# Moving the low-half subtraction of every second attention head from GpSimd to VectorE

## What was changed

For units of layer 0 with an even number (the even head of a pair, 256 of the 576), the subtraction that makes the low half is issued on DVE; for the others (256 odd heads and 64 units of layer 1) it stays on POOL. In DVE's program it stands two slots behind the unit's row maximum: after the maximum and bias of the unit of that slot and what there is of residuals, casts and group norm steps, and before the reciprocal of the sums and the evacuation of the second products. The semaphore of the low halves becomes two, one for each engine, and the transposes and exponentials wait on the one that their unit belongs to.

```diff
--- before.py
+++ after.py
@@ -180,6 +180,13 @@
 EVAC_NO = numbers("pv0", "nm1", "pv1", "gn")
 PV0_NO = numbers("pv0")
 PV1_NO = numbers("pv1")
+
+
+LO_DVE_NO, LO_POOL_NO = {}, {}
+for _slot, _k in UNIT_NO.items():
+    _layer, _u = unit_at(*_slot)
+    _mine = LO_DVE_NO if _layer == 0 and _u % 2 == 0 else LO_POOL_NO
+    _mine[_k] = len(_mine)
 
 UNIT_SLOT = {}
 for _slot in UNIT_NO:
@@ -565,7 +572,7 @@
 
         scores_done, neg_max_done, bias_done = sem("scores_done"), sem("neg_max_done"), sem("bias_done")
         exp_done, inv_done = sem("exp_done"), sem("inv_done")
-        hi_done, lo_done = sem("hi_done"), sem("lo_done")
+        hi_done, lo_dve, lo_pool = sem("hi_done"), sem("lo_dve"), sem("lo_pool")
         turned = [sem(f"turned_{i}") for i in range(BOTH_SLOTS)]
 
         piece_done, staged, evacuated = sem("piece_done"), sem("staged"), sem("evacuated")
@@ -577,6 +584,13 @@
         gn_in, gn_chain = sem("gn_in"), sem("gn_chain")
         pool_chain, z_coef = sem("pool_chain"), sem("z_coef")
         z32_done, z_hi, z_lo = sem("z32_done"), sem("z_hi"), sem("z_lo")
+
+        def wait_lo(engine, k):
+
+            if k in LO_DVE_NO:
+                engine.wait_ge(lo_dve, LO_DVE_NO[k] + 1)
+            else:
+                engine.wait_ge(lo_pool, LO_POOL_NO[k] + 1)
 
         def bank(piece):
             return work[:, PIECE_NO[piece] % 2, :]
@@ -633,7 +647,7 @@
                         dst, before = probs_t1[:, n % RING1], (1, b, u - RING1)
                         if u < RING1:
                             before = (1, b - 1, u - RING1 + TT)
-                    sp.wait_ge(lo_done, k + 1)
+                    wait_lo(sp, k)
                     if before in UNIT_SLOT:
                         sp.wait_ge(piece_done, consumer_no(unit_no(*before)) + 1)
                     sp.dma_start_transpose(dst.rearrange("p s j t -> p (s j) t"), probs_both[k % BOTH_SLOTS])\
@@ -906,7 +920,7 @@
                     col = row_cols(0, u // 2).start + u % 2 if layer == 0 else row_cols(1, u).start
                     act.wait_ge(bias_done, k + 1)
                     if k >= P32_SLOTS:
-                        act.wait_ge(lo_done, k - P32_SLOTS + 1)
+                        wait_lo(act, k - P32_SLOTS)
                     nc.scalar.activation(probs32[k % P32_SLOTS],
                                          scores[:, k % BANKS0, :, :].rearrange("p a t -> p (a t)"), ACT.Exp,
                                          bias=exp_bias[:, k % BANKS0:k % BANKS0 + 1],
@@ -986,6 +1000,11 @@
                     dve.wait_ge(neg_max_done, k + 1)
                     v.tensor_scalar(exp_bias[:, k % BANKS0:k % BANKS0 + 1], neg_max[:, k % BANKS0:k % BANKS0 + 1],
                                     exp_scale[:, layer:layer + 1], LN_PSC, ALU.mult, ALU.add).then_inc(bias_done, 1)
+
+                def split_lo(k):
+                    dve.wait_ge(hi_done, k + 1)
+                    v.tensor_tensor(probs_lo[k % BOTH_SLOTS], probs32[k % P32_SLOTS], probs_hi[k % BOTH_SLOTS],
+                                    ALU.subtract).then_inc(lo_dve, 1)
 
                 def invert_sums(k, layer, u):
                     dve.wait_ge(exp_done, k + 1)
@@ -1115,6 +1134,8 @@
                         if s == GN0_SCALES:
                             norm_scales(0, b + 1)
                     back = earlier(b, s, 2)
+                    if UNIT_NO.get(back) in LO_DVE_NO:
+                        split_lo(UNIT_NO[back])
                     if back in UNIT_NO:
                         layer, u = unit_at(*back)
                         if layer == 1 or u % 2 == 1:
@@ -1142,7 +1163,7 @@
                 def split_lo(k):
                     pool.wait_ge(hi_done, k + 1)
                     g.tensor_tensor(probs_lo[k % BOTH_SLOTS], probs32[k % P32_SLOTS], probs_hi[k % BOTH_SLOTS],
-                                    ALU.subtract).then_inc(lo_done, 1)
+                                    ALU.subtract).then_inc(lo_pool, 1)
 
                 def lo_of_stage(piece):
                     pool.wait_ge(stg_hi, STAGE_NO[piece] + 1)
@@ -1181,7 +1202,7 @@
                          .then_inc(z_lo, 1)
 
                 for b, s in ALL_SLOTS:
-                    if earlier(b, s, 2) in UNIT_NO:
+                    if UNIT_NO.get(earlier(b, s, 2)) in LO_POOL_NO:
                         split_lo(UNIT_NO[earlier(b, s, 2)])
                     for piece in PIECES_AT[(b, s)]:
                         if piece[0] == "pv0":
```

## What the kernel has to compute

```python
def layer0(x):                                   # (8, 512, 32, 32), T = 1024
    xn = group_norm(x, norm_w, norm_b)           # 32 groups
    qkv = einsum('oc,bct->bot', qkv_w, xn) + qkv_b
    q, k, v = split(qkv.reshape(8 * 8, 3 * 64, T), 3, axis=1)
    w = softmax(einsum('bct,bcs->bts', q * scale, k * scale), axis=-1)
    h = einsum('bts,bcs->bct', w, v).reshape(8, 512, T)
    return x + einsum('oc,bct->bot', proj_w, h) + proj_b

def layer1(x):                                   # 1x1 convolutions, one head
    hn = group_norm(x, gn_gamma, gn_beta)
    q, k, v = conv1x1(hn, q_w, q_b), conv1x1(hn, k_w, k_b), conv1x1(hn, v_w, v_b)
    attn = softmax(einsum('bci,bcj->bij', q, k) * c ** -0.5, axis=-1)
    return x + conv1x1(einsum('bcj,bij->bci', v, attn), proj_w, proj_b)
```

## The kernel as it stood

| | before |
|---|---|
| median of 3 runs | 2954.6 us (2954.17 to 2959.98) |
| the profiled execution | 2957.6 us, its span 2955.8 us |
| granted TensorE clock, mean | 0.952 |
| PE busy | 2670.0 us (90%) |
| DVE busy | 1435.6 us (49%) |
| ACT busy | 1818.0 us (62%) |
| POOL busy | 1861.4 us (63%) |

### One profiled run, no edit

The page is one execution under the profiler, slowest core; times in us unless marked ns, Lnnn a source line. Parts: engine busy times, 40 slices in busy tenths (PEclk is TensorE's granted clock), DMA queues, the critical chain, the costliest instruction groups (busy, mean ns, idle before and its releaser), DMA issues.

```text
span 2955.8 us, 61604 instructions
## 1 busy us (share of the span) xinstructions
PE 2670.0 (90%) x25344; PEld 1678.9 (57%) x25344; DVE 1435.6 (49%) x2976; ACT 1818.0 (62%) x2576; POOL 1861.4 (63%) x1300
## 2 busy tenths in 40 slices
PE   8477699998999999998999989999999989999698
PEld 5345454665556655566546655566546655567346
DVE  4255454446634555346544465345544466345403
ACT  1286677457765767556775577656774577656431
POOL 0277768557775668657684678656695577755431
PEclk7599899999999999999999999999999999999799
DMA  5189897679866887778976797768876788568513
GB/s 189 57 155 203 156 180 150 136 144 190 158 143 142 171 163 155 143 146 172 167 143 151 146 175 147 155 143 166 178 152 136 142 189 158 122 127 149 107 29 72
DMA packets 1332376, 436.50 MB, mean 148 GB/s; under 512 B 1252608, under 2 KB 1301888, under 8 KB 1328640
## 3 DMA queue, kind: packets, MB, share of 16 engines
q1 hardware_dynamic: 1332096, 432.56, 73.3%
HBM read 107.40 MB, written 23.07 MB: 44 GB/s over the span
## 4 chain that ended last, share of the span: by engine, by line
PE 68%; POOL 11%; ACT 5%; DVE 5%; issue 4%; DMA 3%; POOLq 0%; ACTq 0%; DVEq 0%; SPq 0%
PE work L729 37%; PE work L805 11%; PE scores L729 10%; PE scores L758 8%; POOL probs_hl L1144 6%; DMA probs_t<-probs_hl 3%; PE work L780 3%; ACT probs L910 2%; DVE small L982 2%; POOL x_z L1180 1%; POOL nat L1149 1%; ACT probs_hl L920 1%; ACT staging L936 1%; POOL att_u L1149 1%; POOL att_u L1155 1%
## 5 line engine op out<-in xcount | busy, mean ns | idle before, releaser
L1144 POOL TENSOR_TENSOR probs_hl<-probs,probs_hl 128x1024 f16<-128x1024 f32 x576 | 1231.5, 2146 | 160.9 <-ACT probs_hl L920 160.2
L982 DVE TENSOR_REDUCE small<-scores 128x1 f32<-128x1024 f32 x576 | 701.0, 1217 | 764.8 <-PE scores L758 422.8
L910 ACT ACTIVATE probs<-scores,small 128x1024 f32<-128x1024 f32 x576 | 687.8, 1194 | 619.6 <-DVE small L987 616.4
L920 ACT ACTIVATE probs_hl<-probs 128x1024 f16<-128x1024 f32 x576 | 603.3, 1047 | 36.1 <-DMA probs_t<-probs_hl 30.1
L758 PE MATMUL scores<-nat 64*128 64x512 f16 x3072 | 382.1, 382 | 78.0 <-ACT probs L910 75.2
L1155 POOL TENSOR_TENSOR att_u<-pv_staging,att_u 128x256 f16<-128x256 f32 (+1 forms) x171 | 91.9, 548 | 559.2 <-DVE pv_staging L1011 559.1
L805 PE MATMUL work<-probs_t,nat 128*64 128x256 f16 x6144 | 377.3, 282 | 46.0 <-DMA probs_t<-probs_hl 46.0
L729 PE MATMUL work<-probs_t,att_u 128*128 128x128 f16 x6144 | 373.5, 225 | 50.2 <-ACT staging L936 27.0
L729 PEld LDWEIGHTS work<-probs_t,att_u 128*128 128x128 f16 x6144 | 366.5, 101 | 54.9 <-ACT staging L936 30.3
L805 PEld LDWEIGHTS work<-probs_t,nat 128*64 128x64 f16 x6144 | 353.8, 114 | 50.5 <-issue 49.4
L729 PE MATMUL work<-z,wqkv_pair 128*128 128x512 f16 x1536 | 354.3, 383 | 12.8 <-issue 9.9
(11 more groups left out here) (111 smaller groups left out, 2368.5 us busy)
## 6 DMA issues: line engine op xcount, KB each, us to landing
wide<-w_wide SPq DMA_DIRECT2D x24, 1024.0 KB, 5.9
xin_g<-x SPq DMA_DIRECT2D x16, 1024.0 KB, 6.6
wqkv_pair<-w_pairs SPq DMA_DIRECT2D x32, 512.0 KB, 4.8
x_z<-x SPq DMA_DIRECT2D x16, 1024.0 KB, 6.1
y<-x_z SPq DMA_DIRECT2D x32, 512.0 KB, 3.7
z_staging<-x SPq DMA_DIRECT2D x56, 256.0 KB, 3.7
probs_t<-probs_hl SPq DMA_TRANSPOSE x576, 4.6
wqkv_pair<-w_pairs SPq DMA_DIRECT2D x32, 256.0 KB, 4.0
```

The lines of the kernel that those rows point to most:

```text
L910: nc.scalar.activation(probs32[k % P32_SLOTS], scores[:, k % BANKS0, :, :].rearrange("p a t -> p (a t)"), ACT.Exp, bias=exp_bias[:, k % BA ...
L920: nc.scalar.activation(probs_hi[k % BOTH_SLOTS], probs32[k % P32_SLOTS], ACT.Copy).then_inc(hi_done, 1)
L982: v.tensor_reduce(neg_max[:, k % BANKS0:k % BANKS0 + 1], scores[:, k % BANKS0, :, :], AX.XY, ALU.max, negate=True).then_inc(neg_max_done, 1)
L1144: g.tensor_tensor(probs_lo[k % BOTH_SLOTS], probs32[k % P32_SLOTS], probs_hi[k % BOTH_SLOTS], ALU.subtract).then_inc(lo_done, 1)
```

## Measured

The edit cost 0.73% of the run time.

| | before | changed |
|---|---|---|
| median | 2957.3 us (2954.17 to 2960.88, 4 runs) | 2976.5 us (2974.92 to 2980.87, 4 runs) |
| ratio to before, 95% interval | | 1.0073 [1.005, 1.0097] |
| the profiled execution | 2957.6 us, span 2955.8 us | 2975.7 us, span 2973.8 us |
| PE busy; idle (span less busy) | 2670.0; 285.8 us | 2665.4; 308.4 us |
| DVE, POOL busy | 1435.6, 1861.4 us | 1771.2, 1398.6 us |

The account below looks back on a forecast made before the run. TensorE was taken to bound the kernel, busy 90% of the span. 50 us of its waits recovered, less 20 us more waiting for exponentials and staging, gave net 30 us less: 2925 us, 2885 to 2968 in eight cases of ten.

Parts of the forecast that it names:

- TensorE bounds the kernel, and only its standing still matters: TensorE's matmuls are busy for 90% of the span; the change can only recover or add time in which TensorE stands still.
- Relief of POOL gives back 50 us: TensorE's waits for layer 1's normalised input, staged pieces, ACT's staging and transposes, 122 us, give 40% back, 50 us.
- DVE's casts, which were to get shorter: Casts on DVE, 412 ns at best and about 900 at the median, looked blocked by POOL and would get shorter.
- The size of the instruction on DVE: Each of 256 subtractions takes about 1.2 us on DVE plus about 0.5 us of blocking by POOL; DVE near 1.85 ms.
- A held DVE delays the second exponential: Subtractions between row maxima on DVE delay a pair's second exponential by up to 1.7 us, mostly hidden; 20 us charged.
- the sum: 50 us back from TensorE's waits against 20 us more waiting for exponentials and staging: net 30 us less, 2925 us.
- the waits that would shrink: TensorE's waits for normalised input, staged piece, ACT's staging and transposes (46.0 us): 122 us, 40% expected back.
- The way to the other side: DVE and POOL subtractions block each other, over 3 us each on DVE, row maxima late: about 2985 us; slower 0.24.

## Looking back

### Why the prediction was wrong

The prediction was 30 us less (2925 us); the kernel became 0.73% slower (interval 0.5% to 0.97%), 2976.5 us beside 2957.3.

**The main cause.** The low halves of the even heads come late while DVE is also held for longer, and the two together cost more than the 0.9% that POOL's relief gives. Each engine works through its program in order, and on DVE the subtraction stands behind evacuations and maxima that wait for TensorE's matmuls. In one stretch of the trace the high half was ready at 1386.85 us and DVE subtracted at 1395.95 us, after 5.58 us of idling for matmuls that the subtraction doesn't need. The transposes are issued in the order of the units, so those of the odd heads were late as well: from the start of the high half to the issue of the transpose 6.55 us became 8.13 us for even heads, and 6.47 us became 7.51 us for odd heads, on average. TensorE's wait for transposes rose from 46.0 to 61.2 us.

Four kernels, all with POOL's subtraction for the even heads gone or cut to 64 of 1024 columns, part the two losses. Where POOL delivers, the hold is a reduction of 1.21 us on DVE that nobody waits for; where DVE delivers, it is the length of its subtraction, 64 columns or 1024. Each field has the ratio to the kernel before, as it ran beside that kernel, and TensorE's wait for transposes:

| | DVE not held, or for 0.42 us on average | DVE held for 1.2 us or more |
|---|---|---|
| POOL delivers the low halves | 0.9909; 42.2 us | 0.9966; 39.8 us |
| DVE delivers those of even heads | 0.9941; 50.8 us | 1.0073; 61.2 us |

With a reduction of 1.21 us in place of the long subtraction, which isn't blocked by POOL, the last field is 1.0084; 58.7 us. Late delivery costs 0.3% without the hold and 1.1%, about 32 us, with it; the hold costs 0.6% with POOL delivering and 1.3% with DVE delivering. Neither is the larger loss by itself: about 0.8% of the 1.7% comes only where both are there. With the hold in place, delivery by DVE raised TensorE's idle time by 25.8 us (282.6 to 308.4), and 21.4 us of that are waits for transposes.

**TensorE bounds the kernel, and only its standing still matters.** Right for this change. Its idle time rose by 22.6 us and the span by 18.0 us. It was 90% busy both times.

**Relief of POOL gives back 50 us (40% of 122 us of waits for staging, normalised inputs, staged pieces and transposes).** Right in kind, wrong in size. With POOL's subtraction for the even heads cut to 64 columns and nothing given to DVE, the ratio was 0.9909 [0.9893, 0.9926], 27 us. The wait for ACT's staging was 27.8 us both before and then, so relief of POOL did not shorten it. The one for transposes fell only from 46.0 to 42.2 us. In the changed kernel DVE's load took part of the rest away: TensorE's wait for layer 1's normalised input, 28.5 us before, was gone with POOL relieved alone (17.4 us of it turned into time without a releaser), but stood at 24.5 us in the changed kernel, and at 24.5 us with DVE held, POOL relieved or not. DVE's casts, which were to get shorter, hardly did: medians of 899 and 918 ns for the two layers before, 880 and 916 ns in the changed kernel (906 and 524 ns with POOL relieved alone).

**The size of the instruction on DVE, 1.2 us and about 0.5 us of blocking.** Nearly right: 1216 ns at the median and 1477 on average, so 0.26 us of blocking. DVE was busy for 1771 us, where 1850 were forecast.

**A held DVE delays the second exponential, for 20 us.** Right, and in size too, as long as POOL delivers: with a reduction of 1.21 us at that place, POOL making all low halves, the time was 1.0071 [1.0051, 1.0091] of before, 21 us. TensorE's wait for exponentials rose from 75.2 to 83.9 us and that for staging from 27.8 to 35.2 us. POOL's relief and this loss add up: multiplied they give 0.998, and together in one kernel they gave 0.9966. With these two terms alone the kernel would have become a little faster. With DVE delivering, the hold costs 1.3% (0.9941 to 1.0073).

**The failed step** is that the sum had no term for when the low half is delivered. It looked at what the subtraction delays behind it on DVE and not at what delays the subtraction. From the end of an even head's high half to the start of its low half it took 2.04 us on average with POOL, and 4.81 us with DVE, by the two traces. The transposes were put among the waits that would shrink, and they grew from 46.0 to 61.2 us. With the relief at its measured 27 us and the 20 us charged for DVE, the sum would still have come out 7 us faster; the kernel was 19 us slower.

**The way to the other side, subtractions of DVE and POOL blocking each other.** The sign came out on that side, but not by that mechanism. Blocking shows in the durations: DVE's subtraction took up to 3133 ns with 1205 at the least, and POOL's mean rose from 2146 to 2267 ns. The Trainium skill says so (SBUF — State Buffer, "Who interferes with whom"): a DVE instruction with two inputs in SBUF contends with a GpSimd instruction that reads SBUF. The trace agrees, and it agrees on the other half of the rule, that one with a single SBUF input does not, outside the modes that use two ports: with a reduction in place of the subtraction (the low halves of the even heads left out), DVE took 1211 ns on average and 1222 at most, and POOL 2137 on average. But that kernel took 1.0084 [1.0063, 1.0105] of before, no less than the changed one. Blocking explains none of the loss that these runs can resolve.

**What stays open.** With a subtraction of 64 columns on DVE (420 ns) at the same late place, the transposes were late nearly as much (7.58 us from the start of the high half for even heads), and yet TensorE waited 10.4 us less for them (50.8 beside 61.2 us). Held maxima and late transposes worsen each other; how, is not shown. Perhaps both use up the same lead of the units over the products that need them. Subtracting ahead of the maximum took back 0.5% (1.0024 [1.0011, 1.0037]). There TensorE waited 32.2 us for transposes but 100.5 us for exponentials, while DVE stood 214.4 us in wait for high halves with the maximum behind them. The same place with the 1.21 us reduction in place of the subtraction, POOL delivering, cost 0.35% [0.2%, 0.51%], half of the 0.71% behind the maximum. So either place on DVE has its price, and neither kernel is as fast as the one before.

### What to carry to other kernels

Work that moves from one engine to another takes on everything that stands ahead of it in the new engine's program, above all waits for other engines. Before moving it, read in the timeline when its input is ready and when the new engine gets to that place, not only whether that engine has idle time: DVE was 49% busy, and the subtraction still began 2.8 us later on average. Then ask which queue issues the next step: an in-order queue of transfers makes everything behind the late one late. And price relief and load apart, by cutting the work short on the old engine and by adding a dummy on the new one; here 0.9909 and 1.0071, and 0.9966 with both in one kernel, left 1.1% for something third. Such prices need not add up: late delivery cost 0.3% where DVE was held for 0.42 us and 1.1% where DVE was held by the full instruction.

### What the runs showed of the hardware

That blocking between DVE and POOL can be plain in the durations and absent from the time was not expected: 256 subtractions took 68 us more on DVE than reductions of the same length (378.2 us beside 307.7 for 254, with 2 more of them), and POOL's 320 took 42 us more (725.5 beside 683.7), and the ratios were 1.0073 and 1.0084, no further apart than their intervals.

The other is the share of the granted TensorE clock in small gains. Over all executions with POOL's subtractions for even heads cut to 64 columns and nothing added, it was 0.958 to 0.961, over those of the kernel before on the same chip 0.951 to 0.956; in the two profiled executions PE's busy time fell from 2670.0 to 2652.0 us, though its work was the same. So part of the 27 us that this kernel gained is time at the higher of its two levels (2.4 beside 1.2 GHz), not only idle time saved. Some 6 of the 18 us lie ahead of the first high half, in the preparation of the weights, which the edit does not touch. Nor does a higher clock go with a faster kernel: with DVE held for 1.21 us and POOL not relieved it was 0.957 to 0.960, at 1.0071 of the time. What the clock followed in each place was not tested.
